# One router product on both parts of the weights, expert powers loaded and prepared earlier, and the projection's mean column by products, in a fused attention and mixture-of-experts block on eight cores

## The chip, the cores and the metric

The kernel runs on the 8 cores of one Trainium2 chip, as eight copies of one program. The batch of 16 is split, so each core works on two batch elements; all weights are repeated. The metric is the device time of the slowest core, in microseconds (us). Engines are named as in the profile: PE is TensorE (PEld its weight loads), DVE is VectorE, ACT is ScalarE, POOL is GpSimd, SP is SyncE, which issues every DMA here.

## The reference

`x` is (16, 128, 256), the context (16, 128, 64). Two residual blocks follow each other:

```python
def block1(x, ctx):                      # cross attention, 16 heads of 16, 4 key/value groups
    q = layernorm(x); k = v = ctx
    out = softmax(q k^T / 4) v           # per head
    return x + out @ Wc.T + bc
def block2(x):                           # mixture of experts over 8 shared bases
    xt = layernorm(x)
    probs = softmax(xt @ w_router)       # 128 experts
    topk_w = top-4 of probs, divided by their sum
    basis = silu(xt @ w_gate) * (xt @ w_up)           # 8 bases of 128
    p = amplitudes[..., 0]**2 + amplitudes[..., 1]**2
    mix = p / (sum(p) + 1e-8)                         # 128 experts x 8 bases
    coeff = topk_w * expert_scale[chosen]
    out = sum over chosen e, bases k of coeff_e * mix_ek * basis_k @ w_down
    shared = silu(xt @ shared_gate) * (xt @ shared_up) @ shared_down
    return x + out + shared
```

## The kernel before

The kernel is one block with a hand-written list of calls for each engine; each call is a small function that waits on semaphores, does one step, and raises a semaphore. An engine works through its list strictly in order, so a waiting step holds everything behind it. `n` is the batch element (0 or 1), `h` and `p` are halves of the heads, `half` and `c` halves of the gate/up columns and of the 256 inputs.

**Attention.** DVE and ACT centre and scale `x` (`center`, `q_hi`, `q_lo`, `q_again`, `normalize_second`), PE transposes (`transpose_q`, `transpose_k`), and `max_scores` computes scores once so that DVE can take their row maxima (`maxima`). The maxima go into a spare column of `q_parts`, PE transposes that again (`transpose_q_max`), `scores` computes the scores less the maximum, ACT takes `exps`, PE makes `values`, which are transposed (`transpose_values`), divided (`reciprocal`, `divide`), transposed back (`transpose_attn`) and projected (`project`). The projection matrix `wcT_c` is the transposed `Wc`, centred, with a column 257 that holds minus its mean; before, DVE sums it from PSUM (`sum_projection`, `negate_projection_mean`) and ACT copies it out (`evacuate_wcT`).

**Router and experts.** `y` (the centred residual, unscaled) is transposed (`transpose_y`) and split in a rounded part `yT_hi` (ACT, `y_hi`) and the remainder `yT_lo` (DVE, `y_lo`). All large products use three passes: hi by hi, hi by lo, lo by hi. The weights are split likewise: `weight_hi` rounds (POOL or ACT), `weight_lo` makes the remainder on POOL, in pieces of 512 columns: 0 and 2 are gate, 1 and 3 up, 4 shared. `route` makes the logits; from them come the top four (`best_logits`, `keep_four`, `mark_four`), the exponentials (`negate_top`, `exp_logits`), the chosen weights (`choose`), their transpose, and the coefficients (`mix_experts`, `weigh`). `rsqrt2` on POOL makes the second layer norm's factors, which `negate_top` and every `tanh` wait for. `basis` multiplies gate, up and coefficient on DVE, and a PSUM bank of an up or gate product is free for the next batch element only after its `basis` or `gate` step (`bank_read`: `up(1, 0, 0)` waits until four `basis(0, k)` are done). The sum of the bases goes through POOL for the first element and partly through PE (`add_first_half`, `add_basis`) for the second; `down_shared` and `down_mixed` end the work, then DVE adds the residual and SP stores.

**Expert powers.** ACT squares the amplitudes (`square_amplitudes`, which waits for both `amp` and `escale`, the last but two loads of the SP queue), and five small DVE steps make `mix`. `keep_warm` is a row of products on constants with unused results, on bank 5.

## Time and profile before

| | |
|---|---|
| time, median of 3 runs | 50.31 us (49.37 to 51.41) |
| the profiled execution: its own time | 49.4 us |
| its span on the slowest core (core 0) | 47.3 us; the eight cores 46.2 to 47.3 |
| PE busy on core 0 | 41.8 us, 88% of the span |
| DVE / ACT / POOL busy | 31.2 / 28.0 / 29.7 us |
| granted TensorE clock | 0.993 to 1.000 of full speed |

The profiled execution took 49.4 us as a whole, of which 47.3 us lie between the first and the last instruction of its slowest core; 2.1 us lie around it. It stands 0.9 us under the median of the three runs. A row of the timeline has its start and its length in us from the core's first instruction; rows of PE overlap, because a product's end is counted with its pipeline, so the step from one start to the next is what an instruction costs in a row of like ones.

### The profile page before, as it was taken

The numbers are of one execution on the slowest core, as the hardware profiler recorded it, in microseconds if no ns is written. First come the engines' busy times: TensorE is split into PE (matmuls) and PEld (weight loads), VectorE is DVE, ScalarE is ACT, GpSimd is POOL, SyncE is SP. The second block draws the span as 40 slices with busy tenths as digits, with TensorE's granted clock in tenths as the row PEclk, the third lists the DMA queues.
The fourth block names the chain that finished last, engine by engine and source line by source line (L and its number), as shares of the span: only waits on it lengthen the run. The fifth ranks groups of instructions, "written<-read, shape, count | busy, mean of one in ns | idle before, by whom it ended". The sixth has DMA issues, their size and how long they took to land.

```text
span 47.3 us, 983 instructions; the slowest of 8 cores (46.2 to 47.3 us)
## 1 busy us (share of the span) xinstructions
PE 41.8 (88%) x277; PEld 32.8 (69%) x277; DVE 31.2 (66%) x120; ACT 28.0 (59%) x67; POOL 29.7 (63%) x40
## 2 busy tenths in 40 slices
PE   3999999899999999859999995999999999999200
PEld 2764999598595965527968782978887889998000
DVE  2975889999827850734353978979596999910700
ACT  3933948479999999497939149451859008402000
POOL 3207215459999994259999999991193998930000
PEclk9999999999999999999999999999999999999997
DMA  0396799998999568400000000000000000000060
GB/s 0 104 137 194 237 258 208 156 193 281 346 344 195 77 143 283 146 5 0 0 0 0 0 0 0 14 0 0 0 0 0 0 0 0 0 0 0 0 222 0
DMA packets 3876, 4.19 MB, mean 89 GB/s; under 512 B 800, under 2 KB 2848, under 8 KB 3872
## 3 DMA queue, kind: packets, MB, share of 16 engines
q1 hardware_dynamic: 3872, 4.14, 34.4%
q8 instruction: 2, 0.03, 0.3%
q14 instruction: 2, 0.02, 0.1%
HBM read 3.88 MB, written 0.26 MB: 87 GB/s over the span
## 4 chain that ended last, share of the span: by engine, by line
PE 41%; SPq 20%; DMA 20%; DVE 6%; issue 4%; ACT 2%; DVEq 0%; ACTq 0%
PE bank L798 24%; DMA escale<-in_L_ffn_expert_scale 20%; SPq L295 5%; SPq L305 4%; SPq L304 3%; PE bank L780 3%; PE bank L879 3%; DVE mix L1195 3%; PE bank L762 2%; SPq L307 2%; PE bank L867 2%; PE bank L884 2%; PE bank L737 1%; SPq L301 1%; ACT probs L497 1%
## 5 line engine op out<-in xcount | busy, mean ns | idle before, releaser
L355 POOL TENSOR_TENSOR w_lo<-w_all,w_hi 128x512 fp32r<-128x512 f32 x10 | 12.6, 1288 | 0.0
L798 PE MATMUL bank<-w_hi,yT_hi 128*128 128x512 f32 (+1 forms) x22 | 9.2, 416 | 0.0
L798 PE MATMUL bank<-w_hi,yT_lo 128*128 128x512 f32 (+1 forms) x22 | 8.2, 374 | 0.0
L798 PE MATMUL bank<-w_lo,yT_hi 128*128 128x512 f32 (+1 forms) x22 | 8.2, 374 | 0.0
L648 PE MATMUL bank<-const-bfloat16-1.0 128*128 128x256 bf16 x30 | 6.2, 372 | 0.8 <-PEq L1316 0.8
L1035 DVE TENSOR_REDUCE q_parts<-bank 128x4 fp32r<-128x512 f32 x8 | 5.4, 689 | 1.6 <-PE bank L689 1.2
L648 PEld LDWEIGHTS bank<-const-bfloat16-1.0 128*128 128x128 bf16 x30 | 3.5, 130 | 2.2 <-issue 0.7
L798 PEld LDWEIGHTS bank<-w_hi,yT_lo 128*128 128x128 f32 x22 | 4.1, 188 | 0.8
L497 ACT ACTIVATE probs<-bank 128x512 f32<-128x512 f32 x8 | 4.6, 602 | 0.1
L798 PEld LDWEIGHTS bank<-w_hi,yT_hi 128*128 128x128 f32 x22 | 4.2, 191 | 0.6
L798 PEld LDWEIGHTS bank<-w_lo,yT_hi 128*128 128x128 f32 x22 | 4.2, 190 | 0.5
L1153 DVE SCALAR_TENSOR_TENSOR bases<-bank,coeff,gated 128x128 f32<-128x128 f32 x16 | 4.4, 343 | 0.1
L562 ACT ACTIVATE tanh_g<-bank,rstd 128x512 f32<-128x512 f32 x4 | 2.7, 687 | 2.3 <-PE bank L798 2.3
L349 POOL TENSOR_TENSOR w_hi<-w_all,const-float32-1.0 128x1024 fp32r<-128x1024 f32 x2 | 3.7, 1894 | 0.5 <-DVE q_parts L1011 0.5
L328 POOL TENSOR_TENSOR rstd<-var_eps,neg_half 128x1 f32<-128x1 f32 x2 | 1.2, 600 | 4.2 <-DVE var_eps L993 4.2
L689 PE MATMUL bank<-kT,qT 128*128 128x256 f32 x16 | 3.3, 308 | 0.0
L718 PE MATMUL bank<-q_maxT,kT 128*128 128x256 f32 x16 | 3.3, 315 | 0.0
L1139 DVE SCALAR_TENSOR_TENSOR gated<-tanh_g,bank 128x512 f32<-128x512 f32 x4 | 2.7, 685 | 0.7 <-ACT tanh_g L562 0.7
L718 PEld LDWEIGHTS bank<-q_maxT,kT 128*128 128x128 f32 x16 | 2.3, 189 | 1.2 <-ACT q_maxT L491 1.2
L534 ACT ACTIVATE w_hi<-w_all 128x1024 fp32r<-128x1024 f32 x3 | 3.1, 1052 | 0.0
L491 ACT ACTIVATE q_maxT<-bank 128x512 fp32r<-128x512 f32 x4 | 2.5, 613 | 0.9 <-PE bank L703 0.9
L737 PE MATMUL bank<-probs,v_ones 128*32 128x256 f32 x32 | 2.6, 391 | 0.5 <-ACT probs L497 0.5
(132 smaller groups left out, 98.3 us busy)
## 6 DMA issues: line engine op xcount, KB each, us to landing
w_all<-in_L_ffn_w_gate SPq DMA_DIRECT2D x2, 512.0 KB, 6.8
w_all<-in_L_ffn_w_up SPq DMA_DIRECT2D x2, 512.0 KB, 11.2
rows<-in_x SPq DMA_DIRECT2D x2, 128.0 KB, 3.0
wc_sb<-in_L_xattn_Wc SPq DMA_DIRECT2D x1, 256.0 KB, 4.6
w_all<-in_L_ffn_shared_w_gate SPq DMA_DIRECT2D x1, 256.0 KB, 11.2
w_all<-in_L_ffn_shared_w_up SPq DMA_DIRECT2D x1, 256.0 KB, 11.6
down_sb<-in_L_ffn_shared_w_down SPq DMA_DIRECT2D x1, 256.0 KB, 8.7
out<-out_sb SPq DMA_DIRECT2D x2, 128.0 KB, 2.2
```

Source lines behind the costliest of these rows:

```text
L349: nc.gpsimd.tensor_tensor(piece(w_hi, i), piece(w_all, i), nc.const_aps.tensor(1.0, [P, KC, W], F32), ALU.mult).then_inc(w_hi_done[i], 1)
L355: nc.gpsimd.tensor_tensor(piece(w_lo, i)[:, c, :], piece(w_all, i)[:, c, :], f32(piece(w_hi, i)[:, c, :]), ALU.subtract).then_inc(w_lo_don ...
L497: nc.scalar.activation(probs[n][v][:, :, :].rearrange("t x s -> t (x s)"), ps_score[v % 2][:, :], ACT.Exp, scale=SCORE_SCALE).then_inc(pro ...
L534: nc.scalar.activation(piece(w_hi, i), piece(w_all, i), ACT.Copy).then_inc(w_hi_done[i], 1)
L562: nc.scalar.activation(tanh_g[half][n][:, :], ffn_bank(n, "gate", half)[:, :], ACT.Tanh, scale=rstd2[n][:, 1:2]).then_inc(tanh_done[half][ ...
L648: nc.tensor.matmul(dst[:, 0:W // 2], ones[:, 0:P], ones[:, 0:W // 2], start=True, stop=True)
L689: t = nc.tensor.matmul(ps_max[p][:, 2 * T * j:2 * T * (j + 1)], qT[n][:, h, 2 * p + j, :], kT[:, n, h, :, :].rearrange("r a t -> r (a t)") ...
L718: t = nc.tensor.matmul(ps_score[p][:, 2 * S * a:2 * S * (a + 1)], kT[:, n, h, a, :], q_maxT[n][:, h, 2 * p:2 * p + 2, :].rearrange("r j s ...
L737: t = nc.tensor.matmul(ps_pv[h][at:at + VW, 0:2 * S], v_ones[n][:, 2 * h + a, :], probs[n][2 * h + p][:, 2 * a:2 * a + 2, :].rearrange("t ...
L798: t = nc.tensor.matmul(ffn_bank(n, what, half)[:, 0:width], l[n][:, c, :], r[:, c, col:col + width], start=(c == 0 and i == 0), stop=(c == ...
L1035: nc.vector.tensor_reduce(places[:, p, :, :, 3 * DH], ps_max[p][:, :].rearrange("s (j a t) -> s j a t", a=2, t=T), AX.X, ALU.max).then_inc ...
L1153: nc.vector.scalar_tensor_tensor(out=bases[n][:, k, :], in0=src, scalar=coeff[n][:, k:k + 1], in1=gated[half][n][:, i * I:(i + 1) * I], op ...
```

## The change

In the diff `sum_projection` of the changed kernel is a step of PE, `negate_projection_mean` and `mix_powers` are steps of ACT and `add_logits` is one of DVE. Five things change, and the lists of calls of PE, ACT, DVE and POOL are written in another order.

1. `router_hi` and `router_lo` become one tile, `router_parts`, with the two parts side by side. `route` multiplies `yT_hi` by both at once (256 columns wide) and adds `yT_lo` by the rounded part to the first half: four products where there were six. The two halves are added by a new DVE step, `add_logits`, which takes the place of ACT's `copy_logits`.
2. The column of means of the projection is made by four products with a column of ones on PE (`sum_projection`), into bank 5, and scaled by ACT (`negate_projection_mean`), in place of one reduction and two small steps on DVE. PE waits for ACT's step before it uses bank 5 again.
3. `amp` and `escale` are loaded right behind the router's weights, ahead of the up weights.
4. `mix` is made by ACT (`mix_powers`) from `mix_scale`, a one-column DVE step (`scale_inverse`), in place of a DVE step over 8 columns.
5. `q_lo` of the second element moves from DVE to POOL.

```diff
-            for i, (l, r) in enumerate(((yT_hi, router_hi), (yT_hi, router_lo), (yT_lo, router_hi))):
-                t = nc.tensor.matmul(ps_route[n][:, LOG:LOG + E], l[n][:, c, :], r[:, c, :],
-                                     start=(c == 0 and i == 0), stop=(c == KC - 1 and i == 2))
+            nc.tensor.matmul(ps_route[n][:, LOG:LOG + 2 * E], yT_hi[n][:, c, :],
+                             router_parts[:, c, :, :].rearrange("p b e -> p (b e)"), start=(c == 0), stop=False,
+                             skip_group_check=True)
+            t = nc.tensor.matmul(ps_route[n][:, LOG:LOG + E], yT_lo[n][:, c, :], router_parts[:, c, 0, :],
+                                 start=False, stop=(c == KC - 1), skip_group_check=True)
...
+            def add_logits(n):
+                dve.wait_ge(route_ps, n + 1)
+                dve.wait_ge(consts_made, CONSTS)
+                nc.vector.tensor_reduce(logits[n][:, 0:E], ps_route[n][:, LOG:LOG + 2 * E].rearrange("s (b e) -> s e b", b=2),
+                                        AX.X, ALU.add).then_inc(logits_done, 1)
...
+            def sum_projection():
+                pe.wait_ge(wc_loaded, 16)
+                for c in range(KC):
+                    for m in range(KC):
+                        t = nc.tensor.matmul(ps_mean[:, c:c + 1], wc_sb[:, m, c * P:(c + 1) * P],
+                                             nc.const_aps.tensor(1.0, [P, 1], F32), start=(m == 0), stop=(m == KC - 1))
+                t.then_inc(wc_sum_ps, 1)
+            def negate_projection_mean():
+                act.wait_ge(wc_sum_ps, 1)
+                nc.scalar.activation(wcT_c[:, :, D], ps_mean[:, 0:KC], ACT.Copy, scale=-1.0 / D).then_inc(wc_mean_done, 1)
...
+            def mix_powers():
+                act.wait_ge(amp_step, 6)
+                nc.scalar.activation(mix[:, :], power[:, :], ACT.Copy, scale=mix_scale[:, 0:1]).then_inc(amp_step, 1)
-                nc.vector.tensor_scalar(mix[:, :], power[:, :], power_rec[:, 0:1], escale[:, 0:1],
-                                        ALU.mult, ALU.mult).then_inc(amp_step, 1)
+                nc.vector.tensor_scalar(mix_scale[:, :], power_rec[:, 0:1], escale[:, 0:1], None, ALU.mult).then_inc(amp_step, 1)
...
             transpose_k(1)
+            transpose_q(0, 1)
             keep_warm(2, bank[5])
-            transpose_q(0, 1)
             max_scores(0, 0)
+            max_scores(0, 1)
+            sum_projection()
             transpose_projection()
-            max_scores(0, 1)
-            keep_warm(6, bank[5])
+            max_scores(0, 2)
+            pe.wait_ge(wc_mean_done, 1)
+            keep_warm(3, bank[5])
             transpose_q_max(0, 0)
+            max_scores(0, 3)
```

Three places of the new lists follow. First ACT, from the second element's third `exps` to the roundings of the weights, before:

```order
L497 ACTIVATE probs<-bank 128x512
L530 ACTIVATE amp_sq<-amp 128x16
L526 ACTIVATE router_hi<-router_sb 128x256
L497 ACTIVATE probs<-bank 128x512
L510 ACTIVATE yT_hi<-bank 128x256
L506 ACTIVATE attnT<-bank 128x128
L502 ACTIVATE valuesT<-bank 128x256
L534 ACTIVATE w_hi<-w_all 128x2x512 x2
```

and in the changed kernel:

```order
L508 ACTIVATE probs<-bank 128x512 x2
L541 ACTIVATE amp_sq<-amp 128x16
L508 ACTIVATE probs<-bank 128x512
L513 ACTIVATE valuesT<-bank 128x256
L521 ACTIVATE yT_hi<-bank 128x256
L537 ACTIVATE router_parts<-router_sb 128x2x128
L549 ACTIVATE w_hi<-w_all 128x2x512
L513 ACTIVATE valuesT<-bank 128x256
```

`router_hi` has moved from ahead of `yT_hi` to behind it, and one `values` copy from behind to ahead of it.

Next DVE, around the expert powers and the first element's top four, before:

```order
L1187 TENSOR_SCALAR power_den<-power_sum 128x1
L1191 RECIPROCAL power_rec<-power_den 128x1
L1087 TENSOR_SCALAR var<-moments 128x1 x3
L1045 TENSOR_TENSOR attn<-bank,den_rec 128x2x4x16
L1097 MAX top<-logits 128x8
L1107 MEMSET top 128x4
L1061 TENSOR_SCALAR x_mean<-bank,mean_in 128x1
L1067 TENSOR_TENSOR y<-bank,xcb 128x256
L1195 TENSOR_SCALAR mix<-power,power_rec,escale 128x8
L1102 TENSOR_SCALAR neg_top<-top,rstd 128x1
L1111 MATCH_REPLACE replaced<-top,logits 128x132
```

and in the changed kernel:

```order
L1112 TENSOR_REDUCE logits<-bank 128x128
L1118 MAX top<-logits 128x8
L1200 TENSOR_REDUCE power<-amp_sq 128x8
L1204 TENSOR_REDUCE power_sum<-power 128x1
L1208 TENSOR_SCALAR power_den<-power_sum 128x1
L1212 RECIPROCAL power_rec<-power_den 128x1
L1216 TENSOR_SCALAR mix_scale<-power_rec,escale 128x1
L1123 TENSOR_SCALAR neg_top<-top,rstd 128x1
L1128 MEMSET top 128x4
L1075 TENSOR_SCALAR x_mean<-bank,mean_in 128x1
L1081 TENSOR_TENSOR y<-bank,xcb 128x256
```

`neg_top` now stands ahead of the second element's residual `y`, and no step over `mix` stands between them.

Last POOL, from the second element's `q_parts` to its second `rstd`, before:

```order
L343 TENSOR_TENSOR q_parts<-q_parts,const-float32-1.0 128x2x4x16 x2
L338 COPY v_ones<-ctx_sb 128x4x16
L349 TENSOR_TENSOR w_hi<-w_all,const-float32-1.0 128x2x512 x2
L355 TENSOR_TENSOR w_lo<-w_all,w_hi 128x512 x3
L361 TENSOR_TENSOR xcb<-bias_c,xc 128x256
L366 TENSOR_TENSOR router_lo<-router_sb,router_hi 128x256
L355 TENSOR_TENSOR w_lo<-w_all,w_hi 128x512
L361 TENSOR_TENSOR xcb<-bias_c,xc 128x256
L355 TENSOR_TENSOR w_lo<-w_all,w_hi 128x512
L383 TENSOR_TENSOR rstd<-var,neg_half 128x2
L355 TENSOR_TENSOR w_lo<-w_all,w_hi 128x512 x5
L383 TENSOR_TENSOR rstd<-var,neg_half 128x2
```

and in the changed kernel, the later part of it:

```order
L366 TENSOR_TENSOR xcb<-bias_c,xc 128x256
L360 TENSOR_TENSOR w_lo<-w_all,w_hi 128x512
L371 TENSOR_TENSOR router_parts<-router_sb,router_parts 128x2x128
L360 TENSOR_TENSOR w_lo<-w_all,w_hi 128x512 x2
L388 TENSOR_TENSOR rstd<-var,neg_half 128x2
L360 TENSOR_TENSOR w_lo<-w_all,w_hi 128x512 x4
L377 TENSOR_TENSOR down_lo<-down_sb,down_hi 128x512
L360 TENSOR_TENSOR w_lo<-w_all,w_hi 128x512
L388 TENSOR_TENSOR rstd<-var,neg_half 128x2
```

The remainder of the down weights (`down_lo`) has moved from behind the second `rstd` to ahead of it, and ahead of the last `w_lo`.

## Rows read from the trace of the kernel before

**Rows 1.** Span and granted clock of core 4 of the eight.

```profile
core 4: 47.1 us, clock 1.000
```

**Rows 2.** PE's timeline: start, length, line, tiles, count, idle before.

```profile
9.33 0.54 PE L703 MATMUL bank<-ident_r,q_parts 128*128 128x128 f32 x4 [0.22 <-DVE q_parts L1035]
...
18.75 0.60 PE L762 MATMUL bank<-wcT_c,attnT 128*128 128x257 f32 x2
...
21.50 0.64 PE L737 MATMUL bank<-probs,v_ones 128*32 128x256 f32 x8 [0.73 <-ACT probs L497]
...
29.89 0.30 PE L780 MATMUL bank<-router_hi,yT_hi 128*128 128x128 f32 x1 [0.49 <-DVE yT_lo L1071]
...
30.59 0.45 PE L798 MATMUL bank<-w_hi,yT_hi 128*128 128x512 f32 x1
...
39.22 0.28 PE L798 MATMUL bank<-w_hi,yT_hi 128*128 128x256 f32 x1
39.34 0.28 PE L798 MATMUL bank<-w_lo,yT_hi 128*128 128x256 f32 x1
...
41.92 1.06 PE L867 MATMUL bank<-ident_f,bases 128*128 128x128 f32 x8
```

**Rows 3.** Busy tenths of ACT in 40 slices of the span.

```profile
ACT  3933948479999999497939149451859008402000
```

**Rows 4.** ACT's timeline.

```profile
10.94 0.84 ACT L450 ACTIVATE wcT_c<-bank,wcT_c 128x256 f32<-128x256 f32 x2
...
20.44 0.21 ACT L530 ACTIVATE amp_sq<-amp 128x16 f32<-128x16 f32 x1 [0.83 <-DMA escale<-in_L_ffn_expert_scale]
20.57 0.40 ACT L526 ACTIVATE router_hi<-router_sb 128x256 fp32r<-128x256 f32 x1
...
21.35 0.37 ACT L510 ACTIVATE yT_hi<-bank 128x256 fp32r<-128x256 f32 x1
...
22.21 0.38 ACT L502 ACTIVATE valuesT<-bank 128x256 f32<-128x256 f32 x1 [0.32 <-PE bank L737]
```

**Rows 5.** The same step in ACT's timeline of core 4.

```profile
19.82 0.21 ACT L530 ACTIVATE amp_sq<-amp 128x16 f32<-128x16 f32 x1
```

**Rows 6.** DVE's timeline.

```profile
9.58 0.68 DVE L1016 TENSOR_REDUCE wc_sum<-bank 128x2 f32<-128x512 f32 x1
...
24.14 0.15 DVE L1187 TENSOR_SCALAR power_den<-power_sum 128x1 f32<-128x1 f32 x1
...
25.77 0.30 DVE L1097 MAX8 top<-logits 128x8 f32<-128x128 f32 x1 [0.90 <-ACT logits L547]
...
26.89 1.32 DVE L1195 TENSOR_SCALAR mix<-power,power_rec,escale 128x8 f32<-128x8 f32 x1
...
29.34 0.41 DVE L1071 TENSOR_TENSOR yT_lo<-bank,yT_hi 128x256 fp32r<-128x256 f32 x1
...
34.54 2.15 DVE L1153 SCALAR_TENSOR_TENSOR bases<-bank,coeff,gated 128x128 f32<-128x128 f32 x8
```

**Rows 7.** POOL's timeline.

```profile
9.55 0.40 POOL L343 TENSOR_TENSOR q_parts<-q_parts,const-float32-1.0 128x128 fp32r<-128x128 f32 x1 [0.39 <-DVE q_parts L1004]
...
10.61 3.74 POOL L349 TENSOR_TENSOR w_hi<-w_all,const-float32-1.0 128x1024 fp32r<-128x1024 f32 x2 [0.49 <-DVE q_parts L1011]
...
18.70 0.72 POOL L361 TENSOR_TENSOR xcb<-bias_c,xc 128x256 f32<-128x256 f32 x1 [0.62 <-ACT bias_c L521]
21.11 0.73 POOL L366 TENSOR_TENSOR router_lo<-router_sb,router_hi 128x256 fp32r<-128x256 f32 x1 [1.68 <-ACT router_hi L526]
...
25.64 6.27 POOL L355 TENSOR_TENSOR w_lo<-w_all,w_hi 128x512 fp32r<-128x512 f32 x5
31.87 0.69 POOL L383 TENSOR_TENSOR rstd<-var,neg_half 128x2 f32<-128x2 f32 x1
34.63 1.29 POOL L372 TENSOR_TENSOR down_lo<-down_sb,down_hi 128x512 fp32r<-128x512 f32 x1 [2.07 <-ACT down_hi L538]
```

**Rows 8.** The loads by size and us from issue to landing.

```profile
w_all<-in_L_ffn_shared_w_up SPq DMA_DIRECT2D x1, 256.0 KB, 11.5
```

More of the change, by code:

```diff
@@ L91, in build @@
         wc_sb = sb("wc_sb", [P, KC, D])
-        wc_sum = sb("wc_sum", [P, KC])
         wcT_c = sb("wcT_c", [P, KC, D + 1])
         router_sb = sb("router_sb", [P, KC, E])
-        router_hi = sb("router_hi", [P, KC, E], F32R)
-        router_lo = sb("router_lo", [P, KC, E], F32R)
+        router_parts = sb("router_parts", [P, KC, 2, E], F32R)
         down_hi = sb("down_hi", [P, 2, D], F32R)
@@ L177, in build @@
         ps_w = bank[7]
+        ps_mean = bank[5]
         ps_pv = [bank[1], bank[7]]
@@ L409, in _ @@
             copy_values(0)
+            q_lo(0)
             q_again(0)
             q_again(1)
+            q_lo(1)
+            weight_hi(0)
+            weight_lo(0, 0)
+            weight_hi(2)
+            weight_lo(0, 1)
+            add_bias(0)
             copy_values(1)
-            weight_hi(0)
-            weight_hi(2)
-            weight_lo(0, 0)
-            weight_lo(0, 1)
+            add_bias(1)
             weight_lo(2, 0)
-            add_bias(0)
             split_router_lo()
             weight_lo(2, 1)
-            add_bias(1)
             weight_lo(4, 0)
@@ L1011, in q_lo @@
                 nc.vector.tensor_tensor(q_place(n, h, 1), half_of(normed[n], h), f32(q_place(n, h, 0)), ALU.subtract).then_inc(q_lo_done[n], 2)
-            def sum_projection():
-                dve.wait_ge(wcT_ps, 1)
-                nc.vector.tensor_reduce(wc_sum[:, :], ps_w[:, :].rearrange("p (c n) -> p c n", c=KC), AX.X, ALU.add
-                                        ).then_inc(wc_sum_done, 1)
-            def negate_projection_mean():
-                dve.wait_ge(wc_sum_done, 1)
-                for c in range(KC):
-                    nc.vector.tensor_scalar(wcT_c[:, c, D:D + 1], wc_sum[:, c:c + 1], -1.0 / D, None, ALU.mult).then_inc(wc_mean_done, 1)
             def evacuate_qT_first(half):
@@ L1240, in _ @@
             divide(0, 1)
-            mean_of_inputs(0)
+            add_projection(0)
             mean_of_residual(0)
-            add_projection(0)
+            stats2_of(0)
+            moments2_of(0)
+            y_lo(0)
             reciprocal(1, 0)
+            variance2(0)
             divide(1, 0)
-            stats2_of(0)
-            y_lo(0)
-            moments2_of(0)
             reciprocal(1, 1)
+            divide(1, 1)
+            add_logits(0)
+            best_logits(0)
             add_powers()
@@ L1253, in _ @@
             invert_powers()
-            variance2(0)
-            divide(1, 1)
-            best_logits(0)
+            scale_inverse()
+            negate_top(0)
             keep_four(0)
@@ L1259, in _ @@
             add_projection(1)
-            mix_powers()
-            negate_top(0)
             mark_four(0)
+            stats2_of(1)
             choose(0)
-            half_reciprocal(0)
-            y_lo(1)
-            stats2_of(1)
-            gate_shared(0)
-            guard_sum(0)
-            moments2_of(1)
+            y_lo(1)
+            guard_sum(0)
+            gate(0, 0)
+            moments2_of(1)
+            invert_sum(0)
+            gate_shared(0)
+            variance2(1)
+            add_logits(1)
+            half_reciprocal(0)
+            half_reciprocal(1)
             shared_basis(0)
-            invert_sum(0)
-            variance2(1)
+            gate(0, 1)
+            weigh(0)
             best_logits(1)
-            gate(0, 1)
-            gate(0, 0)
             keep_four(1)
-            half_reciprocal(1)
-            weigh(0)
+            mark_four(1)
             negate_top(1)
-            mark_four(1)
-            choose(1)
-            guard_sum(1)
             for k in range(0 * HALF_K, (0 + 1) * HALF_K):
```

141 lines of the change are left out of this document (71 added, 70 removed).

## The prediction

> **What bounds the kernel now.** I read the spans of the cores, then PE's timeline from its end back to its last idle stretch, then the engine that each idle stretch waits for. PE is busy in nearly all of the span, so an instruction taken off another engine gives nothing unless PE waited for it. From 29.89 us on PE has no idle stretch; ahead of 29.89 it idles 0.49 us for `y_lo(1)`, and ahead of 21.50 it idles 0.73 us for `exps(1, 3)` [rows 2]. So the time is the moment at which PE gets the first element's `y` parts, plus the expert products with one stall, plus the tail. Ahead of that moment ACT is the bound: its digits stand at 9 from the tenth slice to the sixteenth [rows 3], and it stops at 19.61 us only to wait 0.83 us for `escale`, with `router_hi`, `exps(1, 3)` and `y_hi(0)` queued behind [rows 4]. The second stall starts on DVE: `mix` takes 1.32 us for 8 columns, and `neg_top`, the exponentials, `choose` and only then `y_lo(1)` stand behind it [rows 6].
>
> **Start, up to the first `transpose_q_max` (9.33 us before) [rows 2].** PE gains nothing here. It now runs four one-column products and `max_scores(0, 2)` ahead of it, and has three warming products instead of six. A one-column product is not in the trace; its bound from below is zero, from above a 256-column one, 0.12 us [rows 2], since like these it is bounded by its weight load: I take 0.11 each, 0.45. `max_scores(0, 2)` adds 0.3, which it later gives back, and three warming products fewer give some 0.3 back. ACT also now copies `kT` ahead of the last `q_again`, which lets `transpose_q(0, 1)` slip some 0.1. Against this DVE drops 0.68 us of `wc_sum` and 0.2 behind it [rows 6] and both `q_lo`, so its four first `maxima` are done near 11.0 us. Net +0.2 at `transpose_q_max(0, 0)`; ends -0.2 and +0.5. The new wait of PE on `wc_mean_done` has ACT's small copy behind `kT` of the second element, which ends near 8.8 us, before PE has finished `max_scores(0, 2)` (near 9.2); what it would hold is the warming row and everything behind it. `escale`'s and `amp`'s issues move ahead of the up and shared loads on SP; the price comes below.
>
> **Attention, up to `project(0, 1)` (18.75 us before) [rows 2].** `wcT_c` is copied ahead of the first `q_max` while ACT would wait for PE, no longer between `qT` and the first `exps`: its two steps are 0.84 us, some 0.70 of it in the way [rows 4], and that is off ACT's chain. With the late start (+0.2) and 0.1 for `q_lo` on POOL, which `transpose_q(1, 0)` now waits for (two inputs; the nearest row is `q_again`, 0.40 us [rows 7], ends 0.3 and 0.6), `exps(0, 0)` comes 0.4 earlier. On ACT's list the second `attnT` stands ahead of `exps(1, 1)` instead of behind it and the last `q_max`, which brings `project(0, 1)` another 0.25 forward, to 18.1: -0.65 in all.
>
> **`y_hi(0)` and `y_lo(0)`.** ACT no longer waits for `escale` there: if small loads take about as long from issue as the router's neighbours, they land well ahead of 19 us. That takes 0.83, the square 0.13 stays on the list, `router_hi` (0.40, of which some 0.30 is in the way) goes behind `y_hi(0)`, and one `values` copy (0.35, [rows 4]) comes ahead of it. -0.65 - 0.83 - 0.30 + 0.35 is -1.45 us on core 0 for `y_hi(0)`, at 19.9. The load wait was hiding nothing else; what is late next is `router_lo` on POOL, 0.73 us after a `router_hi` that ends near 20.5, so ready at 21.3. The new list puts `gate(0, 0, 0)` ahead of `route(0)`, which covers it just so.
>
> **Expert products.** The first products start 1.45 earlier. `route` costs 30.59 less 29.89, 0.70 us, for six products now, and the two quarter products show 0.12 for 256 columns (39.34 less 39.22) [rows 2]; four of them make 0.46 if the wide one costs as in that row, so 0.24 off for each route (ends: 0, if 256 columns cost double the 128-column ones, and 0.24). `add_logits` reads 256 columns of PSUM, as `y_lo` does in 0.41 us [rows 6], and I take 0.45 (ends 0.3 and 0.7); ACT's copy was 0.90 us late for DVE because it stood behind a weight rounding [rows 6], and now no engine is between. `y_lo(1)` no longer stands behind `mix`, so the 0.49 stall goes. `route(1)` starts 1.45 + 0.24 + 0.49, some 2.15 us earlier, at 27.75.
>
> **The price of `mix`.** The row of 1.32 us starts at 26.89 and ends at 28.2, within 0.1 us of one of the five `w_lo` (1.25 each from 25.64) [rows 6, 7], while a one-column step, `power_den`, takes 0.15 under a running `w_lo` [rows 6]. So I price `scale_inverse` at 0.15 and `mix_powers` on ACT at 0.2. The Trainium skill, "SBUF — State Buffer", section "Who interferes with whom", says that VectorE and GpSimd share a port pair as an exclusive lock, which a `tensor_scalar` between SBUF operands can want, and that the later one blocks fully; the row agrees. By that rule ACT never waits and the sum stands. Were `mix` slow in itself, ACT would spend 1.3 us ahead of `tanh_shared(0)`, the bank of the shared product would come free about 0.6 us late, and the gain would be 0.6 less.
>
> **What is late next: POOL.** Before, POOL works from 10.61 to 32.56, with 0.62 and 1.68 us of waits for `bias_c` and `router_hi`, and `down_lo` (1.29) comes after [rows 7]. Now both waits go, but it starts `w_hi(0)` at 11.1 because two `q_lo` (0.85) come in front (`copy_values` moves behind), and `down_lo` and a copy of 0.24 stand ahead of the second `rstd`. 11.1 + 21.95 - 2.30 + 1.29 + 0.24 is 32.3, and with small slips 32.6: `rstd` of the second element is no earlier than before, while PE is 2.1 to 2.3 us ahead. On the way each piece of `w_lo` is just in time (`w_lo(1, 0)` at 28.2, wanted at 28.25). On DVE `negate_top(1)` waits for that `rstd`, and all eight `basis(0, k)` are queued behind it, 0.27 us each [rows 6]; four of them free the bank of `up(1, 0, 0)`. 32.6 + 0.2 + 1.1 is 33.9, and PE wants it at 33.65: a new wait of 0.3. Another 0.15 comes at `transpose_chosen(1)` or at `add_first_half`, whose sums run on POOL. So from -2.15 at `route(1)`, less 0.24 for its own products, plus 0.45, plus 0.1 of slips: the `add_basis` row, 41.92 before [rows 2], comes at 40.1, -1.85 on core 0. What follows is unchanged.
>
> **The slowest core.** Core 0 waits 0.83 us for `escale`; core 4, of 47.1 us [rows 1], starts its square at 19.82 with no wait marked [rows 5]. So the other cores keep only what core 0 gets without the wait for the load. Core 4 is 0.3 us behind core 0 at the first `maxima`, which stays. Its end moves by about 1.55 relative to core 0's old end. The predicted gain is therefore 1.6 us: 49.4 less 1.6 is 47.8 for an execution like the profiled one, and 50.31 less 1.6 is 48.7 against the median. I give 48.6, a little for what core 0's larger part is worth in runs in which the loads land late on many cores.
>
> **Rivals.** (A) *POOL is the bound all through.* Every piece of `w_lo` is wanted within 0.1 us of when it is ready, and `q_lo`, `add_bias` and `down_lo` stand ahead. If POOL is 0.8 us later than summed, because `normed` of the second element comes late or its steps wait for DVE, PE stands still at `up(0, 0, 0)` and again at `up(1, 0, 0)`, and 0.8 of the 1.6 remain: 49.5. For it speaks that POOL has no slack left; against it that its steps all have rows. 18%. (B) *The loads pay.* Two small loads (0.5 and 0.7 us of issue) now stand ahead of 1.5 MB; if `shared_up`, which landed 11.5 us after its issue [rows 8], near 20.1, comes 0.8 later or more, `weight_hi(4)` holds ACT, and behind it the `values` copy that PE's gates are queued behind. Time 49.4. 9%. (C) *The stalls were the whole story.* No new wait comes up, PE is bound throughout: 2.3 us off, 48.0. 13%. (D) *Slower.* DVE's order: eight `basis(0, k)` behind `negate_top(1)`, behind POOL's second `rstd`. If that `rstd` comes later than 34.6 us, 2.0 later than summed, PE's wait at `up(1, 0, 0)` eats the whole lead, and each further 0.1 is a loss; two late pieces of POOL (an idle wait on `w_loaded[0]`, a wait for `down_hi`, which ACT makes only after `y_hi(1)`) would do it: at 3 us late, 51.0. For it speaks that `down_hi` was a wait of 2.07 us before [rows 7]; against it that its order on ACT is now right behind `y_hi(1)`, near 27 us, 2 us before POOL wants it. 5%. (E) *It does not do what it says*: the wide product costs double, the stall at `route(1)` stays because the second residual now stands behind `neg_top(0)`, which waits for the first `rstd`, near 24.5; 0.9 us off, 49.4. 7%. The forecast itself, 47.7 to 49.1, has 48%.
>
> **How the numbers follow.** A measurement of this kernel can tell 2% from no change, 1.0 us, so 49.3 is the bound. The forecast, C, and small parts of B and E lie under it: 0.48 less 0.02, 0.13, and 0.12 of A, B and E together, whose times lie within 0.2 of the bound: 0.71. The rest of A, B and E is 0.24 within 2%, and D 0.05 slower. The range for 8 in 10 takes in C's end and A, B and E: 47.5 to 50.0; the three runs of before lie 2 us apart, which alone asks for such a width.
>
> **What would show it.** ACT's `amp_sq` without a wait; `y_hi(0)` near 19.9 and `y_lo(0)` near 20.2; no idle of PE ahead of `route(1)`, which starts near 27.8 with four products in 0.46 us; `mix` 0.2 us on ACT, `mix_scale` 0.15 on DVE; POOL's second `rstd` near 32, with DVE waiting for it and PE idle some 0.3 us ahead of `up(1, 0, 0)`; `add_basis` near 40.1. The prediction is wrong if the first `transpose_q_max` comes later than 9.9, if ACT waits at a weight rounding near 20.5, or if POOL's second `rstd` comes later than 33.5.

## The result

| | before | changed |
|---|---|---|
| time, median of 6 runs each | 49.84 us (49.08 to 51.41) | 48.70 us (48.51 to 49.71) |
| ratio of the times | | 0.987, 95% interval 0.983 to 0.991 |
| the profiled execution: its own time | 49.4 us | 48.51 us |
| its span on the slowest core | 47.3 us (core 0) | 46.5 us (core 5) |

The kernel became 1.3% faster, about 0.65 us of 49.8. The forecast was 48.6 us against a median of 50.31, a gain of 1.6 to 1.7 us. Some executions of either kernel take over 1.5% more than its fastest; the ratios in this document compare the others, so 0.987 is not the quotient of the two medians (0.977). The time lies in the stated range, but the gain is less than half of what was forecast, and the gain is what the steps have to answer for.

The comparison needs a clock that leaves out how late the first inputs land: the first `transpose_k` of the changed kernel starts between 4.79 and 5.74 us on its eight cores. I count each row from the core's own first `transpose_k` on PE, and take the median of the eight cores. The columns are the starts of the first `transpose_q_max`, the first `exps`, `project(0, 1)`, `y_hi(0)`, the first product of `route(1)`, POOL's second `rstd` of the second norm, and the `add_basis` row.

| us from the first `transpose_k` | q_max | exps | project(0, 1) | y_hi(0) | route(1) | 2nd rstd | add_basis |
|---|---|---|---|---|---|---|---|
| before | 4.04 | 6.35 | 13.46 | 15.42 | 23.96 | 25.94 | 36.00 |
| changed | 4.42 | 6.56 | 13.09 | 14.96 | 23.12 | 27.14 | 35.31 |

The medians hide one thing. Three of the eight cores before wait for `escale` (cores 0, 3 and 5) and reach `add_basis` at 36.37 to 36.55 us. The earliest core of each execution reaches it at 35.48 before and at 35.26 in the changed kernel, only 0.22 us sooner, and `y_hi(0)` at 14.94 in both. The gain at `y_hi(0)` is therefore that of the cores that had waited.

PE in the changed kernel, core 5: start, length, line, tiles, count, idle before. The first rows answer to [rows 2].

```profile
7.31 0.50 PE L695 MATMUL bank<-ident_r,q_parts 128*128 128x128 f32 x4 [0.21 <-ACT q_parts L474]
...
8.36 0.95 PE L674 MATMUL bank<-const-float32-1.0,wc_sb 128*128 128x1 f32 x8
9.17 0.63 PE L665 MATMUL bank<-ident_f,wc_sb 128*128 128x128 f32 x4
...
10.15 0.53 PE L722 MATMUL bank<-ident_r,q_parts 128*128 128x128 f32 x4
10.51 0.47 PE L708 MATMUL bank<-kT,qT 128*128 128x256 f32 x2
11.18 0.50 PE L695 MATMUL bank<-ident_r,q_parts 128*128 128x128 f32 x4 [0.20 <-POOL q_parts L343]
...
21.77 0.47 PE L821 MATMUL bank<-w_hi,yT_hi 128*128 128x512 f32 x1 [0.20 <-DVE yT_lo L1085]
...
28.81 0.28 PE L800 MATMUL bank<-router_parts,yT_hi 128*128 128x256 f32 x1
28.93 0.23 PE L803 MATMUL bank<-router_parts,yT_lo 128*128 128x128 f32 x1
28.99 0.33 PE L800 MATMUL bank<-router_parts,yT_hi 128*128 128x256 f32 x1
29.16 0.22 PE L803 MATMUL bank<-router_parts,yT_lo 128*128 128x128 f32 x1
29.29 0.47 PE L821 MATMUL bank<-w_hi,yT_hi 128*128 128x512 f32 x1
...
41.02 1.06 PE L890 MATMUL bank<-ident_f,bases 128*128 128x128 f32 x8
```

The idle stretch ahead of `route(1)` is gone, and its products take 0.48 us (29.29 less 28.81) for the 0.70 of before. The four new products of the mean column take 0.81 us (9.17 less 8.36), and every later row of the start stands behind them.

The wait of PE ahead of `up(1, 0, 0)` is a wait of its weight load (PEld, same core):

```profile
34.99 0.19 PEld L821 LDWEIGHTS bank<-w_hi,yT_hi 128*128 128x128 f32 x1 [0.25 <-DVE bases L1174]
```

ACT, DVE and POOL of the same core. They answer to [rows 4], [rows 6] and [rows 7].

```profile
9.35 0.18 ACT L454 ACTIVATE wcT_c<-bank 128x2 f32<-128x2 f32 x1 [0.35 <-PE bank L674]
9.44 0.51 ACT L488 ACTIVATE normed<-xc,rstd 128x256 f32<-128x256 f32 x1
...
19.55 0.21 ACT L541 ACTIVATE amp_sq<-amp 128x16 f32<-128x16 f32 x1
...
20.68 0.38 ACT L521 ACTIVATE yT_hi<-bank 128x256 fp32r<-128x256 f32 x1
...
28.88 0.30 ACT L545 ACTIVATE mix<-power,mix_scale 128x8 f32<-128x8 f32 x1
```

```profile
23.84 0.41 DVE L1112 TENSOR_REDUCE logits<-bank 128x128 f32<-128x256 f32 x1
...
25.27 0.21 DVE L1216 TENSOR_SCALAR mix_scale<-power_rec,escale 128x1 f32<-128x1 f32 x1
...
33.67 0.21 DVE L1123 TENSOR_SCALAR neg_top<-top,rstd 128x1 f32<-128x1 f32 x1 [0.78 <-POOL rstd L388]
33.81 2.16 DVE L1174 SCALAR_TENSOR_TENSOR bases<-bank,coeff,gated 128x128 f32<-128x128 f32 x8
```

```profile
10.12 0.46 POOL L349 TENSOR_TENSOR q_parts<-normed,q_parts 128x128 fp32r<-128x128 f32 x1 [1.55 <-ACT normed L488]
10.53 0.40 POOL L343 TENSOR_TENSOR q_parts<-q_parts,const-float32-1.0 128x128 fp32r<-128x128 f32 x1
...
25.36 5.04 POOL L360 TENSOR_TENSOR w_lo<-w_all,w_hi 128x512 fp32r<-128x512 f32 x4
30.36 1.30 POOL L377 TENSOR_TENSOR down_lo<-down_sb,down_hi 128x512 fp32r<-128x512 f32 x1
31.62 1.29 POOL L360 TENSOR_TENSOR w_lo<-w_all,w_hi 128x512 fp32r<-128x512 f32 x1
32.86 0.70 POOL L388 TENSOR_TENSOR rstd<-var,neg_half 128x2 f32<-128x2 f32 x1
```

`amp_sq` waits for nothing, and `mix` costs 0.30 us on ACT and `mix_scale` 0.21 on DVE, for the 1.32 of before. On POOL `q_lo` waits for `normed`, which waits on ACT's list behind the scaled mean column, which waits 0.35 us for PE's products. At the other end POOL's second `rstd` comes 1.20 us later than before on the common clock, and DVE stands 0.78 us in front of it with its eight `basis` steps behind.

### The profile page after: what moved, and what is told of

The parts are those of the page before. It is cut to its first block, busy times and chain, and to the rows that moved or that the text cites. A ratio compares the mean times of both kernels' runs of the same rounds, so it can differ in the third digit from the quotient of the medians.

```text
span 46.5 us, 985 instructions; the slowest of 8 cores (45.5 to 46.5 us)
## 1 busy us (share of the span) xinstructions
PE 41.8 (90%) x278; PEld 32.6 (70%) x278; DVE 29.9 (64%) x117; ACT 27.8 (60%) x67; POOL 30.5 (66%) x42
## 2 busy tenths in 40 slices
DMA packets 3876, 4.19 MB, mean 90 GB/s; under 512 B 800, under 2 KB 2848, under 8 KB 3872
## 3 DMA queue, kind: packets, MB, share of 16 engines
q1 hardware_dynamic: 3872, 4.14, 34.8%
## 4 chain that ended last, share of the span: by engine, by line
PE 77%; DMA 8%; issue 3%; ACT 3%; DVE 1%; SPq 1%; ACTq 0%
PE bank L821 32%; DMA ctx_sb<-in_ctx 8%; PE bank L739 5%; PE bank L758 5%; PE bank L708 5%; PE bank L783 4%; PE bank L902 3%; PE bank L695 3%; PE bank L722 2%; PE bank L766 2%; PE bank L890 2%; PE bank L907 2%; PE bank L772 2%; PE bank L674 2%; ACT q_parts L474 1%
## 5 line engine op out<-in xcount | busy, mean ns | idle before, releaser
L393 POOL TENSOR_TENSOR sum<-bases 128x512 f32<-128x512 f32 x1 | 1.3, 1293 | 2.5 <-DVE bases L1174 2.5
L561 ACT ACTIVATE bank<-logits,neg_top,rstd 128x128 f32<-128x128 f32 x2 | 0.9, 458 | 3.3 <-DVE neg_top L1123 3.3
```

## The experiments

Each was timed against the kernel before on one chip. "q_max", "exps" and so on are medians on the common clock of the table above, and a table at the end of this section has them all.

### Single parts put on the kernel before

**loads_only.** The two small loads early, nothing else.

```diff
+            sp.dma_start(amp[:, :, :], amplitudes).then_inc(amp_loaded, 16)
+            sp.dma_start(escale[:, :], expert_scale.rearrange("(e a) -> e a", a=1)).then_inc(amp_loaded, 16)
             load_weights(1, w_up, 0)
```

> The kernel before with the two small loads, amp and escale, moved ahead of the up weights and nothing else. Theory 1 (the load wait was worth something only on the cores that had it): no wait of ScalarE at the square of the amplitudes on any core, y_hi(0) 0.7 to 0.9 us nearer to the first transpose_q_max on those cores than the 12.02 us of core 0, the others unchanged near 11.15 us, and 0.2 to 0.4 us off the slowest core. Theory 2 (the wait set the time): 0.8 us off. Rival (the small loads hold up the large ones): a wait of ScalarE or GpSimd for a weight piece, and the time the same or up to 0.5 us longer.

Ratio 0.992 (0.989 to 0.995), 0.4 us: theory 1. No core waits at the square. From `project(0, 1)` to `y_hi(0)` all eight cores take 1.73 or 1.74 us, as core 4 did before, where core 0 took 2.60. The wait cost three cores 0.6 to 0.9 us of that stretch, and 0.4 us of it reaches the time of the kernel.

**mix_only.** The last step of the expert powers split, on the old lists.

```diff
-                nc.vector.tensor_scalar(mix[:, :], power[:, :], power_rec[:, 0:1], escale[:, 0:1], ALU.mult, ALU.mult)
+                nc.vector.tensor_scalar(mix_scale[:, :], power_rec[:, 0:1], escale[:, 0:1], None, ALU.mult)
...
+                nc.scalar.activation(mix[:, :], power[:, :], ACT.Copy, scale=mix_scale[:, 0:1])
```

> The kernel before with the expert powers' last step split: a one-column product on VectorE (scale_inverse) in the same place, and the product over 8 columns on ScalarE behind tanh(0, 0). If the 1.32 us row was a wait for GpSimd's running remainder step, the one-column step takes 0.15 to 0.25 us, ScalarE's step 0.2 to 0.3 us, the idle stretch of TensorE ahead of route(1) (0.49 us) goes and the time falls by 0.4 us. If the one-column step waits as well, it takes 1.2 us or more and nothing is gained. If the stall was hidden behind another, the step is short and the time falls by less than 0.2 us.

Ratio 0.997 (0.992 to 1.002), which does not tell 0.2 from 0.4 us. The trace tells more: the one-column step takes 0.20 to 0.21 us on each core, and on core 0 the stretch from `y_hi(0)` to `route(1)` falls from 8.54 to 7.90 us. (Two cores of that profiled execution took 208 us where the others took 46 to 47, and are left out.)

**mix_loads.** Both edits.

> Both edits on the kernel before: loads ahead of the up weights, and the expert powers' last step split. If the two stalls lie one behind the other on the same chain, the gains add up: 0.6 to 0.8 us off the slowest core, which would be the whole gain of the changed kernel (0.65 us by its ratio of 0.987). If a new wait takes their place, less than the larger of the two.

Ratio 0.979 (0.974 to 0.985): 1.0 us, more than expected and, though the two intervals touch, more than the whole changed kernel gains. With two edits of a few lines, `add_basis` comes 1.0 us earlier (34.99 for 36.00), where the changed kernel has 0.7. DVE and PE of core 1, whose `route(1)` starts without an idle stretch:

```profile
26.05 0.21 DVE L1201 TENSOR_SCALAR mix_scale<-power_rec,escale 128x1 f32<-128x1 f32 x1
26.17 0.21 DVE L1108 TENSOR_SCALAR neg_top<-top,rstd 128x1 f32<-128x1 f32 x1
```

```profile
28.41 0.22 PE L786 MATMUL bank<-router_hi,yT_hi 128*128 128x128 f32 x1
28.46 0.27 PE L786 MATMUL bank<-router_lo,yT_hi 128*128 128x128 f32 x1
```

**mix_loads_router.** The router's parts side by side added to that, and `add_logits` in place of `copy_logits`.

```diff
+                    nc.tensor.matmul(ps_route[n][:, LOG:LOG + 2 * E], yT_hi[n][:, c, :],
+                                     router_parts[:, c, :, :].rearrange("p b e -> p (b e)"), start=(c == 0), stop=False)
...
-            copy_logits(0)
...
+            add_logits(0)
             best_logits(0)
```

> The kernel before with three parts of the change and its own lists of calls: loads early, the powers' last step split, and the router's parts side by side with add_logits on VectorE. Against mix_loads (ratio 0.979) the two routes lose 0.24 us each by the forecast's sum: 0.4 to 0.5 us less, ratio near 0.970. Rival: VectorE's add_logits (0.41 us in the changed kernel) waits for route(0) where it stands, ahead of the second residual, or lengthens the chain to rstd and neg_top, and half or more of it is lost: ratio 0.975 to 0.98.

Ratio 0.978 (0.970 to 0.986), the same as without it. The products did get shorter: PE's first gate product comes 0.17 us earlier. The gain is gone behind `route(1)`, and not where the rival put it. PE's weight load ahead of `up(0, 1, 1)` waits 0.47 us for POOL's last-but-one remainder (core 1, until 30.18 us). All eight cores have this wait, by 0.46 to 0.48 us, and no core of `mix_loads` has it. The view of waits in the window 29 to 31.5:

```profile
PEld bank L798 <- POOL w_lo L355: 0.5, 1, 0.5
```

**mean_only.** The mean column by four one-column products on PE, scaled by ACT, on the old lists. ACT's copy of the projection also moves, ahead of the first `q_max`. The places on PE:

```diff
+            sum_projection()
             transpose_projection()
             max_scores(0, 1)
-            keep_warm(6, bank[5])
+            pe.wait_ge(wc_mean_done, 1)
+            keep_warm(3, bank[5])
```

> The kernel before with only the mean column of the projection by four one-column products on TensorE, scaled by ScalarE, the projection copied out ahead of the first q_max, three warming products instead of six behind a wait for the scaled column. Theory: a one-column product costs 0.20 us and not the 0.11 us of the forecast, so four of them 0.8 us; transpose_q_max(0, 0) comes 0.3 to 0.5 us later relative to the first transpose_k than before, and the earlier copy of the projection gives some of it back on ScalarE: time the same within 0.3 us. Rival (the forecast's sum): transpose_q_max(0, 0) at most 0.2 us later and 0.3 us gained at project(0, 1).

Ratio 1.020 (1.015 to 1.026), a loss of 1.0 us, beyond both expectations. The products cost what the changed kernel shows, but in this place `max_scores(0, 1)` stands behind them, DVE waits 0.64 us for it, and PE then 0.41 us for DVE. PE, core 3:

```profile
8.09 0.95 PE L669 MATMUL bank<-const-float32-1.0,wc_sb 128*128 128x1 f32 x8
8.90 0.64 PE L660 MATMUL bank<-ident_f,wc_sb 128*128 128x128 f32 x4
9.29 0.48 PE L703 MATMUL bank<-kT,qT 128*128 128x256 f32 x2
...
10.56 0.54 PE L717 MATMUL bank<-ident_r,q_parts 128*128 128x128 f32 x4 [0.41 <-DVE q_parts L1040]
```

The first `transpose_q_max` is 0.6 us late. At the first `exps` only 0.15 of that is left, because the projection is copied out earlier, but the kernel is 0.5 late again at `project(0, 1)`. This prices that placement, not the one of the changed kernel.

### Parts taken out of the changed kernel

**mean_back.** The mean column made by DVE again. With it ACT's copy of the projection (`evacuate_wcT`) goes back behind the first copies of `q_max` and `qT`; all else is as changed.

```diff
-            evacuate_wcT()
             evacuate_q_max(0, 0)
             evacuate_qT(1, 0)
+            evacuate_wcT()
...
-            sum_projection()
             transpose_projection()
             max_scores(0, 2)
-            pe.wait_ge(wc_mean_done, 1)
...
             q_hi(1, 1)
+            sum_projection()
+            negate_projection_mean()
             maxima(0, 3)
```

> The changed kernel with only the mean column taken back: summed by VectorE from PSUM behind q_hi(1, 1), the projection copied out behind the qT copy of the second element, no products of one column and no wait of TensorE for the scaled column. Theory (the mean column on TensorE lost what the rest won): transpose_q_max(0, 0) comes 0.6 to 0.8 us nearer to the first transpose_k, and the time is 0.4 to 0.8 us under the changed kernel's, ratio to before near 0.975. Rival (the new orders need it: with the column on VectorE, its maxima and ScalarE's first exps come later): the same as the changed kernel within 0.2 us, ratio near 0.987.

Ratio 1.000 (0.996 to 1.003). My theory falls, and the rival holds with more than it asked: in the new lists the products on PE are worth 1.3%. `transpose_q_max` does come 0.4 us earlier, but the first `exps` come 0.65 later. ACT and PE of core 3 show why:

```profile
11.97 0.60 ACT L493 ACTIVATE qT<-bank 128x512 fp32r<-128x512 f32 x1 [0.75 <-PE bank L681]
12.46 0.84 ACT L457 ACTIVATE wcT_c<-bank,wcT_c 128x256 f32<-128x256 f32 x2
13.18 1.09 ACT L504 ACTIVATE probs<-bank 128x512 f32<-128x512 f32 x2
```

```profile
11.36 0.51 PE L681 MATMUL bank<-ident_r,q_parts 128*128 128x128 f32 x4 [0.53 <-POOL q_parts L343]
```

PE waits 0.53 us for POOL's `q_again`, which stands behind `q_lo`. ACT waits for PE, and only then copies the projection, which its list holds back until there; DVE's sum and its scaling are done only 0.3 us before ACT's `qT` step starts. `transpose_q(1, 0)` starts 5.37 us from the first `transpose_k` here and 5.44 in the changed kernel (earliest core of each), though the first `transpose_q_max` is 0.4 apart. So with `q_lo` on POOL, `transpose_q(1, 0)` is what the first `exps` hang on, and the products on PE pay because they let ACT copy the projection before that wait ends. I take from this that the loss at the start of the changed kernel is shared by the products and by POOL.

**loads_late.** The two small loads put back behind the shared weights.

> The changed kernel with only the two small loads put back behind the shared weights. Theory (the early loads carry what the slowest core gains; the other parts only pay the mean column back): ScalarE waits for escale at the square of the amplitudes, 0.5 to 1.0 us on the cores where it lands late, with the last exps and y_hi(0) behind it; ratio to before 0.995 to 1.005, so 0.4 to 0.8 us over the changed kernel. Rival (the changed kernel's later weight landings balance it): the ratio stays within 0.003 of 0.987.

Ratio 0.990 (0.984 to 0.996), whose interval holds the changed kernel's 0.987 and the theory's lower end: the runs leave it open. The trace shows the mechanism on three cores, with waits of 0.69, 0.56 and 0.98 us; core 7:

```profile
20.38 0.22 ACT L541 ACTIVATE amp_sq<-amp 128x16 f32<-128x16 f32 x1 [0.98 <-DMA escale<-in_L_ffn_expert_scale]
```

### Steps moved in the changed kernel

**rstd_first.** POOL's second `rstd` moved ahead of the last two remainders, and `down_lo` behind the last `w_lo`.

```diff
             weight_lo(1, 1)
-            split_down_lo()
+            rsqrt2(1)
             weight_lo(3, 1)
-            rsqrt2(1)
+            split_down_lo()
```

> The changed kernel with only GpSimd's second rstd moved ahead of down_lo and the last remainder of the up weights. Theory (the new wait of TensorE at up(1, 0, 0) is 0.26 us and one more of 0.1 us follows): the wait of VectorE at negate_top(1) goes from 0.78 us to 0.1 us or less, TensorE has no idle stretch there, 0.25 to 0.4 us are gained from route(1) to add_basis. Rival: add_basis is held by GpSimd's sums of the bases, and less than 0.1 us is gained.

Ratio 0.974 (0.964 to 0.984), where the changed kernel has 0.987. From `route(1)` to `add_basis` the kernel takes 11.81 us for 12.19, 0.38 less, as expected. DVE does not wait at `neg_top` any more, and POOL (same core) shows the order:

```profile
32.44 0.21 DVE L1123 TENSOR_SCALAR neg_top<-top,rstd 128x1 f32<-128x1 f32 x1
```

```profile
29.97 0.71 POOL L388 TENSOR_TENSOR rstd<-var,neg_half 128x2 f32<-128x2 f32 x1
31.87 1.31 POOL L377 TENSOR_TENSOR down_lo<-down_sb,down_hi 128x512 fp32r<-128x512 f32 x1
```

**kt_rs.** That, and `q_again(1)` ahead of the copy of `kT`.

```diff
-            evacuate_kT(0)
             q_again(1)
+            evacuate_kT(0)
```

> The changed kernel with two steps moved: ScalarE's last q_again ahead of the copy of kT, and GpSimd's second rstd ahead of down_lo and the last remainder. It splits the gain of the three moves (ratio 0.968 against 0.974 for the second rstd alone). Theory (the wait of TensorE at transpose_q(0, 1), 0.20 us, and its neighbours are what the order at the start costs): transpose_q_max(0, 0) 0.2 to 0.3 us nearer to the first transpose_k than in the changed kernel (4.52 us), the first exps as much. Rival (the order of normalize_second gives all): no change at the first exps, ratio 0.974.

Ratio 0.972 (0.966 to 0.977). By the medians the first `transpose_q_max` and the first `exps` are 0.11 us earlier than in the changed kernel, half of what the theory asked; by the earliest cores (second table below) both are 0.27 earlier, which is what it asked. The times alone do not tell `kt_rs` from `rstd_first`.

**three.** And `normalize_second` ahead of the scaled mean column.

```diff
-            negate_projection_mean()
             normalize_second()
+            negate_projection_mean()
             evacuate_wcT()
```

> The changed kernel with three steps moved in its lists, all products kept: ScalarE's last q_again ahead of the copy of kT, normalize_second ahead of the scaling of the mean column, and GpSimd's second rstd ahead of the last remainder of the weights and of down_lo. Theory (the start and the late rstd are what the changed kernel pays): 0.3 us off at transpose_q_max(0, 0) or, where that is held by the one-column products, 0.35 us off at the first exps; the wait of VectorE for the second rstd (0.78 us) and the idle stretch of TensorE ahead of up(1, 0, 0) (0.26 us) go: 0.5 to 0.8 us under the changed kernel, ratio to before near 0.975. Rival (TensorE is bound there anyway by its own products): under 0.3 us.

Ratio 0.968 (0.959 to 0.976), a gain of 1.6 us over the kernel before. The first `exps` come 0.44 us earlier than in the changed kernel, 0.33 of it by this move (0.26 by the earliest cores): the row that POOL waited for (`normed`) no longer stands behind the products. All products are as in the changed kernel; four calls stand elsewhere. Of the differences at `add_basis`, 0.44 us of 0.72 come from before the first `exps` and 0.37 from behind `route(1)`, with 0.1 lost between.

**four.** And no warming products, with `transpose_q_max(0, 0)` ahead of `max_scores(0, 2)`.

```diff
-            max_scores(0, 2)
-            pe.wait_ge(wc_mean_done, 1)
-            keep_warm(3, bank[5])
             transpose_q_max(0, 0)
+            max_scores(0, 2)
             max_scores(0, 3)
```

> The changed kernel with the three moves (q_again, normalize_second, second rstd) and, on TensorE, transpose_q_max(0, 0) ahead of max_scores(0, 2), with no warming products and no wait for the scaled mean column between them. Theory (four one-column products of 0.8 us and what is queued behind them on TensorE hold the first transpose_q_max): it comes 0.3 us nearer, ratio 0.962 to 0.968. Rival: ScalarE copies the projection until then anyway, so the first q_max copy and the first exps do not move, and VectorE's third maxima come later: no gain or 0.1 us lost against the three moves.

Ratio 0.967 (0.959 to 0.974), not to be told from `three`. `transpose_q_max` came 0.5 us nearer and the first `exps` did not: the rival. The profiled execution is the longest of the five (48.93 us, the others 47.61 to 47.94), and it shows rival (B) of the prediction at work, on four cores, by 0.51 to 2.01 us. ACT and PE of core 4:

```profile
22.61 1.06 ACT L549 ACTIVATE w_hi<-w_all 128x1024 fp32r<-128x1024 f32 x1 [1.95 <-DMA w_all<-in_L_ffn_shared_w_up]
23.57 0.37 ACT L513 ACTIVATE valuesT<-bank 128x256 f32<-128x256 f32 x1
```

```profile
23.99 0.44 PE L766 MATMUL bank<-ident_f,valuesT 128*128 128x128 f32 x2 [1.58 <-ACT valuesT L513]
```

The shared up weights took 13.1 us to land there (before: [rows 8]). `weight_hi(4)` waits, and the `values` copy and PE behind it. In the changed kernel's own profiled execution no core has this wait; `three` has it once, with 0.27 us, and `kt_rs` once, with 0.68.

**accum.** The mean column in a third way, on top of `kt_rs`: ACT takes the row sums while it copies the projection, DVE centres it later. The warming products and the wait for the scaled column go too, and with that column gone `normalize_second` stands behind nothing of it, as in `three`.

```diff
-                    nc.scalar.activation(wcT_c[:, c, 0:D], ps_w[:, c * D:(c + 1) * D], ACT.Identity, bias=wcT_c[:, c, D:D + 1])
+                    nc.scalar.activation(wcT_c[:, c, 0:D], ps_w[:, c * D:(c + 1) * D], ACT.Copy, accum_out=wc_sum[:, c:c + 1])
...
+                    nc.vector.tensor_scalar(wcT_c[:, c, 0:D], wcT_c[:, c, 0:D], wcT_c[:, c, D:D + 1], None, ALU.add)
```

> The mean column made in a third way, with the router, the loads and the powers as in the changed kernel: ScalarE copies the transposed projection uncentred and takes its row sums in the same two steps (accumulator output), VectorE scales the sums and centres the two halves in its idle stretch behind maxima(0, 3); no one-column products on TensorE, no warming products there; q_again and the second rstd moved as in kt_rs. Theory (TensorE's 0.8 us at the start is the price of the mean column, and VectorE has 1.4 us idle later): transpose_q_max(0, 0) 0.7 us nearer to the first transpose_k than the changed kernel's 4.52 us, first exps 0.3 to 0.5 us nearer, ratio 0.955 to 0.965. Rival (the first exps hang on GpSimd's q_lo and ScalarE, not on TensorE): first exps no nearer than 6.24 us, ratio 0.968 or more.

Ratio 0.974 (0.967 to 0.982): the rival. PE is freed of 0.8 us and the first `exps` are only 0.12 nearer than in `kt_rs`, and by the earliest cores where `three` has them, since PE waits 0.60 us for POOL instead. Core 0, DVE and POOL:

```profile
10.54 2.29 DVE L1024 TENSOR_SCALAR wcT_c<-wcT_c 128x256 f32<-128x256 f32 x2
```

```profile
10.32 0.46 POOL L349 TENSOR_TENSOR q_parts<-normed,q_parts 128x128 fp32r<-128x128 f32 x1
10.73 1.94 POOL L354 TENSOR_TENSOR w_hi<-w_all,const-float32-1.0 128x1024 fp32r<-128x1024 f32 x1
```

The two centring steps take 2.29 us together, 1.98 of it the second, and end 0.16 us after POOL's `w_hi` (12.67). A step of the same form and size that meets no POOL step, `center`, takes 0.34 us. This is the stall of `mix` a second time.

### All on the common clock

| us | q_max | exps | project(0, 1) | y_hi(0) | route(1) | 2nd rstd | add_basis | ratio |
|---|---|---|---|---|---|---|---|---|
| loads_only | 4.19 | 6.51 | 13.61 | 15.34 | 23.85 | 25.81 | 35.91 | 0.992 |
| mix_only (six cores) | 4.24 | 6.55 | 13.66 | 15.59 | 23.50 | 26.14 | 35.58 | 0.997 |
| mix_loads | 3.90 | 6.21 | 13.31 | 15.05 | 23.02 | 25.55 | 34.99 | 0.979 |
| mix_loads_router | 3.94 | 6.26 | 13.37 | 15.10 | 22.87 | 25.65 | 35.09 | 0.978 |
| mean_only | 4.62 | 6.51 | 13.98 | 16.13 | 24.66 | 26.62 | 36.69 | 1.020 |
| mean_back | 4.04 | 7.21 | 13.75 | 15.62 | 23.77 | 27.79 | 35.97 | 1.000 |
| loads_late | 4.43 | 6.56 | 13.09 | 15.32 | 23.46 | 27.48 | 35.66 | 0.990 |
| rstd_first | 4.54 | 6.67 | 13.20 | 15.07 | 23.23 | 24.77 | 35.04 | 0.974 |
| kt_rs | 4.31 | 6.45 | 12.96 | 14.84 | 23.04 | 24.59 | 34.86 | 0.972 |
| three | 4.21 | 6.12 | 12.73 | 14.61 | 22.77 | 24.30 | 34.59 | 0.968 |
| four | 3.74 | 6.17 | 12.89 | 14.77 | 23.19 | 24.79 | 34.95 | 0.967 |
| accum | 3.84 | 6.33 | 12.94 | 14.90 | 23.14 | 24.69 | 34.97 | 0.974 |

These medians are rough at the start. The five kernels with the old lists there (before, `loads_only`, `mix_only`, `mix_loads`, `mix_loads_router`) lie between 3.90 and 4.24 us at the first `transpose_q_max`, so a difference of 0.3 us can be chance. The earliest core is steadier: the same five have 3.78 to 3.80 us, and the three with the changed kernel's start have 4.40 or 4.41. By it:

| us, earliest core | q_max | exps | add_basis |
|---|---|---|---|
| before | 3.79 | 6.10 | 35.48 |
| mix_loads | 3.80 | 6.12 | 34.89 |
| changed | 4.40 | 6.54 | 35.26 |
| rstd_first | 4.41 | 6.54 | 34.89 |
| kt_rs | 4.14 | 6.27 | 34.63 |
| three | 4.13 | 6.01 | 34.49 |
| four | 3.57 | 5.99 | 34.59 |
| accum | 3.56 | 6.01 | 34.60 |

## Why the prediction was right and wrong

**Right: the two stalls, their causes and their size.** ACT's wait for `escale` went with the early loads, and was worth 0.4 us to the slowest core. The 1.32 us of `mix` were a wait for POOL: on all eight cores the step ends 0.04 to 0.07 us after one of POOL's remainders (its row of five divided evenly), wherever it started. `route(1)` starts without its 0.49 us, and the steps that took its place cost 0.21 and 0.30 us (forecast 0.15 and 0.2). `mix_loads` shows that these two carry 1.0 us. The Trainium skill, "SBUF — State Buffer", "Who interferes with whom", has VectorE's two-port `tensor_scalar` and GpSimd exclude each other for a whole instruction; the centring steps of `accum`, which end 0.16 us after POOL's `w_hi`, agree.

**Right: what would be late next; its size partly by luck.** POOL's second `rstd`, DVE waiting for it, and PE's weight load 0.23 to 0.25 us idle ahead of `up(1, 0, 0)` (forecast 0.3). But on core 0 that `rstd` is done at 33.25 us and not at 32.6, since POOL begins `w_hi(0)` at 11.54 for 11.1 and still waits 0.51 for the rounded router, and PE is ready for `up(1, 0, 0)` at 34.44 and not at 33.65. The two errors nearly cancel. `rstd_first` takes 0.38 us of this back, against 0.45 in the sum.

**Wrong: the start.** This is the step that failed. I had the first `transpose_q_max` 0.2 us late, and the first `exps` 0.4 early, "with the late start (+0.2) and 0.1 for `q_lo` on POOL". Measured on the common clock they are 0.4 and 0.2 late, and 0.6 and 0.4 by the earliest cores: 0.6 to 0.8 us missing at the first `exps`. Three terms were mis-sized. A one-column product costs 0.20 us, not the 0.11 "since like these it is bounded by its weight load": the products are plain float32, run as eight passes for four, and I took the bound from single-pass ones. `q_lo` on POOL is a chain, not 0.1: `normed`, `q_lo`, `q_again` and only then PE, and its `normed` was queued on ACT behind the scaled column; moving that one call (`three`) gives 0.33 us at the first `exps` (0.26 by the earliest cores). And the copy of `kT` ahead of `q_again`, taken at 0.1, cost PE a wait of 0.21 us; undoing it gives 0.11 by the medians and 0.27 by the earliest cores. What `q_lo` on POOL costs by itself I did not try; that PE waits 0.53 to 0.60 us for POOL there when nothing else holds it (`mean_back`, `accum`) is the evidence.

**Mis-sized: attention to `project(0, 1)`.** Forecast -0.65, measured -0.37 (13.09 for 13.46). From the first `exps` on it went better than the sum, -0.58 against -0.25, so the start's loss was half recovered there.

**Mis-sized: from `y_hi(0)` to `route(1)`.** The sum had 0.24 and 0.49 off; measured is 8.16 for 8.54, 0.38. The parts are there: `mix_loads` has 0.57 for the stall, and the router's products take 0.48 for 0.70. What the sum left out is that the new lists put `transpose_attn(1, 0)` and `project(1, 0)` into this stretch, which had stood ahead of the first products; the latter's row is 0.24 us to the next start, and PE waits 0.20 us for `y_lo(0)` ahead of the first gate product.

**The slowest core.** That the load wait counts only on three cores held. The range held the time; the chance of 0.71 for more than 2% went to the wrong side, because 1.6 us was a sum over core 0 with the start wrong by 0.6. That the forecast of 48.6 us lies within 0.1 us of the measured 48.70 is luck: the median that it was taken from, 50.31, was high, and the six runs of before have 49.84. The changed kernel with four calls moved does reach 1.6 us.

**Rivals.** (A), POOL as the bound: not in the changed kernel up to the second `rstd`, but true in `mix_loads_router`. (B), late shared weights: not in the changed kernel's profiled execution, but seen on one core each of `three` and `kt_rs` and on four of `four`. A version that puts `values(1, 1)` ahead of `weight_hi(4)` on ACT was not tried, so whether it would help is open. (C) and (D) did not occur; of (E) the wide product held its price.

## What to carry to other kernels

Price a step that moves to another engine as the chain it joins there, with what is queued ahead of its operand, not by its own length: `q_lo` moved for 0.1 us and put four steps of three engines in a row. When an engine works through a written list, an edit and its place are one thing; the same mean column cost 2% in one list and gained 1.3% in another, and the four moved calls of `three` were worth a further 1.9 points, where the five parts in their first places had brought 1.3. A short step of VectorE over several columns from SBUF to SBUF, standing on a chain while GpSimd works, is one to look up in the trace: `mix` and the centring waited, while `q_hi` (128 columns) took 0.28 to 0.33 us beside POOL's steps.
